# The front of a linear attention in another order: decays from rounded columns, one table set, keys ahead of values

### Which function is being tuned?

```python
qkv_conv = silu(conv4(hidden @ W_qkv.T))          # causal depthwise convolution over 4 rows
q, k, v = split(qkv_conv)                          # 16, 16 and 32 heads of 128
q = l2norm(q) / sqrt(128); k = l2norm(k)
g = -exp(A_log) * softplus(hidden @ W_a.T + dt_bias)
beta = sigmoid(hidden @ W_b.T)

def step(state, xs):
    q_t, k_t, v_t, g_t, beta_t = xs
    state = state * exp(g_t)[..., None, None]
    kv_mem = einsum('bhvk,bhk->bhv', state, k_t)
    delta = (v_t - kv_mem) * beta_t[..., None]
    state = state + einsum('bhk,bhv->bhvk', k_t, delta)
    return state, einsum('bhvk,bhk->bhv', state, q_t)
```

### What does the change do?

The decays' projection reads the rounded columns XH and XL with a rounded w_ab in three passes, and the last norm of the first feed-forward block no longer writes XT. ScalarE loads one table set that has Exp, Ln, Abs and Copy at the start of the block; beta is made as 1/(1+exp(-x)) with a reciprocal on VectorE. In the front the convolution of the keys, the turn of the decays and the SiLU of keys and queries are ahead of the values' work, five of the seven identity copies move behind the convolutions, the unit keys are ahead of the scans, and the turn of the values is behind the keys' products. For head 0, the keys' products of the second sequence go to banks XB.

```diff
--- before.py
+++ after.py
@@ -656,7 +656,7 @@
                     split(i + 2)
                 high(i)
             if out is None:
-                norm.scalar(nc, act, tail_banks, XT, XH, 0)
+                norm.scalar(nc, act, tail_banks, None, XH, 0)
         @block.vector
         def _(dve):
@@ -775,14 +775,15 @@
-    def __init__(self, ctx, nc, c, XT, w_ab, ab_rows, bank, spare, nbeta, NT, scratch):
-        self.nc, self.c, self.XT, self.bank, self.nbeta, self.NT = nc, c, XT, bank, nbeta, NT
+    def __init__(self, ctx, nc, c, XH, XL, w_ab, ab_rows, bank, spare, nbeta, NT, scratch):
+        self.nc, self.c, self.XH, self.XL, self.bank, self.nbeta, self.NT = nc, c, XH, XL, bank, nbeta, NT
+        self.wH, self.wL = (ctx.enter_context(nc.sbuf_tensor("w_ab_" + k, [P, 2, 64], F32R)) for k in ("high", "low"))
         self.tmp = spare[:, 0, 0:3 * NT * 32].rearrange("p (k t h) -> p k t h", k=3, t=NT)
         self.cols = spare[:, 1, 0:NT * 32]
         self.turned = ctx.enter_context(nc.sbuf_tensor("decay_rows", [P, P], F32))
         self.w, self.row = w_ab, ab_rows
         self.scratch, self.s_scratch = scratch
-        self.s = {k: ctx.enter_context(nc.semaphore("s_ab_" + k)) for k in ("projected", "scalar", "vector", "turned", "kept")}
+        self.s = {k: ctx.enter_context(nc.semaphore("s_ab_" + k)) for k in ("w_high", "w_low", "projected", "scalar", "vector", "turned", "kept")}
     def sync_store(self, sp):
@@ -793,15 +794,25 @@
     def tensor_project(self, pe):
         for tile in range(self.NT):
-            for kk in range(2):
-                last = self.nc.tensor.matmul(self.bank[:, 0, tile * 64:tile * 64 + 64], self.XT[:, kk, tile * P:tile * P + P],
-                                             self.w[:, kk, :], start=kk == 0, stop=kk == 1)
+            for k, (x, w) in enumerate(((self.XH, self.wH), (self.XL, self.wH), (self.XH, self.wL))):
+                if tile == 0 and k in (0, 2):
+                    pe.wait_ge(self.s["w_low" if k else "w_high"], 1)
+                for kk in range(2):
+                    last = self.nc.tensor.matmul(self.bank[:, 0, tile * 64:tile * 64 + 64], x[:, kk, tile * P:tile * P + P],
+                                                 w[:, kk, :], start=k == 0 and kk == 0, stop=k == 2 and kk == 1)
         last.then_inc(self.s["projected"], 1)
     def tensor_turn(self, pe):
-        pe.wait_ge(self.s["scalar"], 5)
+        pe.wait_ge(self.s["scalar"], 6)
         self.nc.tensor.transpose(self.bank[:, 1, 0:P], self.cols, self.c["ident"][:, :]).then_inc(self.s["turned"], 1)
+
+    def scalar_weights(self, act):
+
+        a, s = self.nc.scalar, self.s
+        a.preload_act_table_set("natural_log_exp_and_others")
+        a.activation(self.wH[:, :, :], self.w[:, :, :], ACT.Copy).then_inc(s["w_high"], 1)
+        a.activation(self.row[:, 2, :], self.row[:, 1, :], ACT.Exp).then_inc(s["scalar"], 1)
     def scalar_exp(self, act):
@@ -809,15 +820,14 @@
         z, ex = self.tmp[:, 0, :, :], self.tmp[:, 1, :, :]
         act.wait_ge(s["vector"], 2)
         a.activation(ex, z, ACT.Abs).then_inc(s["scalar"], 1)
-        act.wait_ge(s["scalar"], 1)
+        act.wait_ge(s["scalar"], 2)
         a.activation(ex, ex, ACT.Exp, scale=-1.0).then_inc(s["scalar"], 1)
-        a.activation(self.row[:, 2, :], self.row[:, 1, :], ACT.Exp).then_inc(s["scalar"], 1)
     def scalar_log(self, act):
         a, s = self.nc.scalar, self.s
         ex, ln = self.tmp[:, 1, :, :], self.tmp[:, 2, :, :]
-        act.wait_ge(s["scalar"], 2)
+        act.wait_ge(s["scalar"], 3)
         a.activation(ln, ex, ACT.Ln, bias=self.c["one"][:, 0:1]).then_inc(s["scalar"], 1)
     def scalar_decays(self, act):
@@ -829,11 +839,18 @@
         a.activation(self.cols.rearrange("p (t h) -> p t h", t=self.NT), ex, ACT.Exp, scale=-1.0).then_inc(s["scalar"], 1)
     def scalar_beta(self, act):
-        self.nc.scalar.activation(self.tmp[:, 2, :, :], self.nbeta[:, :, :], ACT.Sigmoid).then_inc(self.s["scalar"], 1)
+
+        act.wait_ge(self.s["vector"], 2)
+        self.nc.scalar.activation(self.nbeta[:, :, :], self.nbeta[:, :, :], ACT.Exp, scale=-1.0).then_inc(self.s["scalar"], 1)
     def scalar_rows(self, act):
         act.wait_ge(self.s["turned"], 1)
         self.nc.scalar.activation(self.turned[:, :], self.bank[:, 1, 0:P], ACT.Copy).then_inc(self.s["kept"], 1)
+
+    def vector_weights(self, dve):
+
+        dve.wait_ge(self.s["w_high"], 1)
+        self.nc.vector.tensor_tensor(self.wL[:, :, :], self.w[:, :, :], self.wH[:, :, :], ALU.subtract).then_inc(self.s["w_low"], 1)
     def vector_inputs(self, dve):
@@ -856,8 +873,10 @@
         v, s, tmp = self.nc.vector, self.s, self.tmp
-        dve.wait_ge(s["scalar"], 6)
-        v.tensor_scalar(self.nbeta[:, :, :], tmp[:, 2, :, :], -1.0, None, ALU.mult).then_inc(s["vector"], 1)
+        dve.wait_ge(s["scalar"], 5)
+        v.tensor_scalar(self.nbeta[:, :, :], self.nbeta[:, :, :], 1.0, -1.0, ALU.add, ALU.mult).then_inc(s["vector"], 1)
+        dve.wait_ge(s["vector"], 5)
+        v.reciprocal(self.nbeta[:, :, :], self.nbeta[:, :, :]).then_inc(s["vector"], 1)
 def linear_attention(nc, c, X, XT, XH, XL, scratch, w_in, w_out, taps, first_loads, MP2, moves, NH, NP):
@@ -923,7 +942,7 @@
         yT = XT
         yH, yL = sb("y_cols_high", [P, 2, 512], F32R), sb("y_cols_low", [P, 2, 512], F32R)
-        decays = Decays(ctx, nc, c, XT, w_ab, ab_rows, bank, sq, nbeta, NT, scratch)
+        decays = Decays(ctx, nc, c, XH, XL, w_ab, ab_rows, bank, sq, nbeta, NT, scratch)
         names = ("kqv_loaded taps_loaded0 taps_loaded1 z_loaded out_loaded out_high out_low y_high y_low kqv_high kqv_low z_high z_low cols proj conv_scaled conv_step conv_done silu_done "
                  "pair spread scanned sq_done ss_done norm_done rnorm rk_cast k_unit v_turned v_kept kk_done mp_done m16_done "
                  "seeded minus_i z_done zs_done y_ready y_masked t_first xt_ready x_kept t_kept w0a w0a_kept r1 r1_kept c1 "
@@ -938,6 +957,9 @@
         def rows_bank(h, half):
             return XB[half] if h == N - 1 else WB
+
+        def keys_bank(m, b, part):
+            return XB[part] if m == 0 and b else PB[K + part]
         narrow = [slice(k * 64, k * 64 + 64) for k in range(4)]
@@ -1012,7 +1034,7 @@
                     pool.wait_ge(s["scanned"], m * 4)
                 else:
-                    pool.wait_ge(decays.s["vector"], 5)
+                    pool.wait_ge(decays.s["vector"], 6)
                 g.tensor_copy(nbs[:, :, :].rearrange("p t (b j) -> p t b j", b=2),
                               nbeta[:, :, m * 2:m * 2 + 2].rearrange("p (b t) j -> p t b j", t=2)).then_inc(s["cols"], 1)
                 pool.wait_ge(s["cols"], m + 1)
@@ -1234,19 +1256,20 @@
                 a.activation(halves(flat(T16), lv, 1), packed(bank[:, XB[1], :], lv), ACT.Copy).then_inc(s["t_kept"], 1)
             def front():
+                decays.scalar_weights(act)
                 kqv_high(0)
                 decays.scalar_exp(act)
+                decays.scalar_log(act)
+                decays.scalar_beta(act)
                 scale_out(0, K)
-                decays.scalar_log(act)
+                decays.scalar_decays(act)
                 scale_out(0, Q)
-                decays.scalar_decays(act)
                 decays.scalar_rows(act)
-                scale_out(0, V0)
-                scale_out(0, V1)
-                decays.scalar_beta(act)
                 a.preload_act_table(ACT.Silu)
                 silu(0, K)
+                scale_out(0, V0)
                 silu(0, Q)
+                scale_out(0, V1)
                 for which in range(2):
                     norm_of(0, which)
                 silu(0, V0)
@@ -1343,7 +1366,7 @@
                     if m >= 3:
                         dve.wait_ge(s["o_done"], (m - 2) * 2)
                 for part in range(2):
-                    v.tensor_tensor(MP2[:, m % 3, 2 * b:2 * b + 2, part, :], bank[:, PB[K + part], 0:384].unsqueeze(1).to_broadcast([P, 2, 384]),
+                    v.tensor_tensor(MP2[:, m % 3, 2 * b:2 * b + 2, part, :], bank[:, keys_bank(m, b, part), 0:384].unsqueeze(1).to_broadcast([P, 2, 384]),
                                     D[:, 2 * b:2 * b + 2, :], ALU.mult).then_inc(s["mp_done"], 1)
             def factors(h):
@@ -1430,19 +1453,27 @@
             def front():
                 v.memset(seed[:, :, P:2 * P], 0.0)
-                for lv in range(LEVELS):
+                def identities(lv):
                     v.tensor_copy(Y16[:, lv, :, :].rearrange("p g (k t) -> p (g k) t", k=4), c["ident16"][:, :].unsqueeze(1).to_broadcast([P, 8, P]))
+
+                decays.vector_weights(dve)
+                identities(0)
+                identities(1)
                 decays.vector_inputs(dve)
-                for ct in range(4):
+                conv(0, K, 1)
+                decays.vector_logs(dve)
+                conv(0, K, 2)
+                conv(0, K, 3)
+                decays.vector_beta(dve)
```

(26 more changed lines are left out.)

### Where does the old version spend its time?

How to read it: one execution, slowest core, us unless ns; L and a number is a source line. 1 busy time by engine, 2 the same in 40 slices (tenths; PEclk the granted TensorE clock), 3 DMA queues, 4 the chain that set the end, 5 groups by cost and what they waited for, 6 DMA issues and landing times. The chain is left out here.

```text
span 792.3 us, 16027 instructions; the slowest of 8 cores (780.0 to 792.3 us)
## 1 busy us (share of the span) xinstructions
PE 700.9 (88%) x6177; PEld 603.9 (76%) x6177; DVE 590.4 (75%) x1100; ACT 441.8 (56%) x994; POOL 368.0 (46%) x362
## 2 busy tenths in 40 slices
PE   6995956589899999999999999999999988749996
PEld 4763845468788888888888888888888877737885
DVE  2683465587898998989989899898998953345554
ACT  2443426155776766676666767676576745315441
POOL 1332422234275574664745647556464453235540
PEclk9997976567999999999999999999999979968998
DMA  8700003214225044040340311302101000640000
GB/s 251 223 1 1 1 0 39 45 41 68 19 63 82 9 74 58 25 81 10 73 82 1 82 35 48 81 2 82 59 23 55 15 14 14 100 73 1 2 1 27
DMA packets 23259, 38.89 MB, mean 49 GB/s; under 512 B 4816, under 2 KB 11024, under 8 KB 22416
## 3 DMA queue, kind: packets, MB, share of 16 engines
q1 hardware_dynamic: 23184, 37.86, 22.6%
HBM read 37.26 MB, written 0.59 MB: 48 GB/s over the span
## 5 line engine op out<-in xcount | busy, mean ns | idle before, releaser
L1323 DVE SCALAR_TENSOR_TENSOR conv_out<-delta_banks,taps_head,conv_out 128x510 f32<-128x510 f32 (+2 forms) x192 | 139.4, 739 | 5.1 <-ACT conv_out L1138 3.1
L1400 DVE TENSOR_TENSOR y<-delta_banks,c_level 128x512 f16<-128x512 f32 x112 | 77.4, 691 | 29.7 <-PE delta_banks L1622 28.1
L1346 DVE TENSOR_TENSOR delta_matrices<-delta_banks,decay 128x768 f32<-128x768 f32 x64 | 58.3, 952 | 23.7 <-PE delta_banks L1571 22.4
L1054 POOL TENSOR_TENSOR y_cols_low<-XT,y_cols_high 128x1024 fp32r<-128x1024 f32 x14 | 33.1, 2367 | 80.1 <-ACT y_cols_high L1164 80.1
L1138 ACT ACTIVATE conv_out<-delta_banks,taps_head 128x512 f32<-128x512 f32 x64 | 43.6, 684 | 38.3 <-PE delta_banks L1532 38.3
L1229 ACT ACTIVATE x<-delta_banks 128x512 f16<-128x512 f32 x80 | 47.6, 595 | 30.4 <-PE delta_banks L1640 30.3
L1331 DVE TENSOR_TENSOR_SCAN decay<-decays_spread,decay_seeds 128x256 f32<-128x256 f32 x64 | 58.1, 908 | 4.4 <-DMA decays_spread<-decay_scratch 4.4
L1532 PE MATMUL delta_banks<-XT_high,w_kqv_high 128*128 128x512 f32 x128 | 57.1, 446 | 2.1 <-POOL w_kqv_low L1027 2.1
L1639 PEld LDWEIGHTS delta_banks<-y,t 128*128 128x128 f16 x640 | 45.6, 104 | 16.1 <-issue 9.7
L1639 PE MATMUL delta_banks<-y,t 128*128 128x64 f16 x640 | 52.8, 199 | 3.0 <-DVE y L1400 2.6
L1234 ACT ACTIVATE t<-delta_banks 128x512 f16<-128x512 f32 x80 | 48.1, 601 | 10.8 <-PE delta_banks L1640 10.8
(11 more groups left out here) (221 smaller groups left out, 2253.7 us busy)
## 6 DMA issues: line engine op xcount, KB each, us to landing
w_kqv_head<-in_w_in SPq DMA_DIRECT2D x16, 512.0 KB, 9.9
decays_spread<-decay_scratch SPq DMA_DIRECT2D x16, 512.0 KB, 8.5
w_z_head<-in_w_in SPq DMA_DIRECT2D x16, 256.0 KB, 4.4
w_out_head<-in_w_out SPq DMA_DIRECT2D x16, 256.0 KB, 7.2
up_words<-in_pg SPq DMA_DIRECT2D x1, 1024.0 KB, 9.7
up_words<-in_pu SPq DMA_DIRECT2D x1, 1024.0 KB, 12.7
up_words<-in_pd SPq DMA_DIRECT2D x1, 1024.0 KB, 15.2
delta_matrices<-in_sg SPq DMA_DIRECT2D x8, 128.0 KB, 5.8
```

The source lines that it names most:

```text
L1323: v.scalar_tensor_tensor(acc[:, :, lag:256], raw[:, :, 0:256 - lag], cw[:, m % 2, ct, 3 - lag:4 - lag], acc[:, :, lag:256], ALU.mult, ALU. ...
L1346: v.tensor_tensor(MP2[:, m % 3, 2 * b:2 * b + 2, part, :], bank[:, PB[K + part], 0:384].unsqueeze(1).to_broadcast([P, 2, 384]), D[:, 2 * b ...
L1400: v.tensor_tensor(Y16[:, lv, :, :].rearrange("p g (b two s) -> p g b two s", two=2, s=1 << lv)[:, :, :, 0, :], bank[:, YB, :].rearrange("p ...
```

### How long did it take before?

| what | value |
|---|---|
| median of 3 executions | 791.28 us (790.29 to 791.49) |
| span of the profiled execution, slowest core (core 4) | 792.3 us |
| spans of the 8 cores in it | 780.0 to 792.3 us |
| mean granted TensorE clock of core 4 | 0.915 |
| PE, PEld, DVE busy | 700.9, 603.9, 590.4 us (88%, 76%, 75%) |
| ACT, POOL busy | 441.8, 368.0 us (56%, 46%) |
| front of the linear attention on core 4 | from 115.2 us to the first level at 154.89 us |

### What happened to the run time?

Run time went down by 1.1%.

The changed kernel takes 783.25 us (median of 4 executions, 779.92 to 787.05), the kernel before 791.38 us (median of 4 executions, 790.29 to 796.75; the first three alone gave 791.28). The ratio is 0.9894, with a 95% interval of 0.9856 to 0.9931: 5.5 to 11.4 us faster. Its profiled execution spans 778.2 us on the slowest core, with all eight cores between 773.1 and 778.2. Some executions of any of these kernels are slower, with a lower granted clock on the cores of one half of the chip (cores 0 to 3 or 4 to 7), and every time and ratio here leaves them out.

A forecast was written before the change was run, and what follows sets the result against it. The prediction took the decays' chain in the front of about 38 us as the bound; 6.7 us of keys' waits and unit keys plus 1.7 us of earlier row copy gave 8.4 us at full price: 782.9 us, range 779.5 to 787.5.

The forecast's parts named there:

- Where the end is set: Front of about 38 us before the first step: no engine full, the chain through decays, store and spread sets the end.
- The keys' waits, 6.7 us: Before head 0's first level: VectorE's two waits of 3.02 us and 0.66 us of unit keys vanish, 6.7 us.
- The row copy, 1.7 us earlier: In the decays' chain: earlier block start, fewer table loads and a shorter queue bring the row copy 1.7 us forward.
- the estimate of 3.5 to 5.5: Decays' projection in the front: 24 narrow matmuls in place of 3.65 us, estimated at 3.5 to 5.5 us.
- The spread should keep its 12.1 us: Between row copy and first scan: the time stays 12.1 us, so an earlier copy moves the scans equally.
- Full price: Behind head 0's first level: everything hangs behind it, so the whole 8.4 us reaches the kernel's end.
- The way to the other side: First steps: TensorE's granted clock rises later, takes back 8.4 us and more, ending near 793 us; slower given 0.03.
- The sum: Whole front: 6.7 us from the keys' waits and unit keys plus 1.7 from the row copy, 8.4 us.

### Why was the prediction near in time and off in its terms?

The front of the linear attention ends with the first level of head 0's triangular solve. Its decays are turned, copied to rows (the row copy), stored, and read back over all partitions (the spread), and from these VectorE makes its scans. The main cause of the measured gain is the keys' part: the second keys' products of head 0 have banks of their own and the unit keys are made before the scans, so both rounds of keys' products are over when VectorE has done its scans and comes to the products with the decays. Done alone it brings head 0's first level 4.6 us forward (mean of eight cores); the decays' part alone (rounded columns, one table set, the other order of convolutions and SiLUs) brings 1.0 us, and both together 6.6 us. This is shown for the front. The time of the keys' part alone, 788.27 us against 794.19, is too uncertain to show it by itself (ratio 0.9786 to 1.0012).

*Where the end is set.* The prediction took the chain through the decays, their store and their spread over the partitions as what sets the front, about 38 us long; on core 4 it is 39.7 us, from 115.2 to 154.89. On all cores of the kernel before and of the changed one the first scan starts when the spread lands. But on three cores of the kernel before (0 to 2) the scans did not hold up what follows: the unit keys waited 0.5 to 1.3 us longer for the norm of the keys. In kernels where the spread came early, VectorE's own work set the first scan, at 27.3 us in the changed kernel's order.

*The keys' waits, 6.7 us.* The prediction added two waits of 3.02 us before the products with the decays and 0.66 us of unit keys, read on core 4. All three are gone on that core, and from first scan to level it took 6.6 us less; on the mean of the cores 6.3. The keys' products did not run wholly beside a wait, as was said: VectorE copied identities first, waited 1.0 us for the spread on core 4 of the changed kernel, and the second round ended beside the scans. The own banks alone, taken back out of the changed kernel, cost 3.1 us. On other cores the waits were shorter: on four cores of the kernel before (1, 3, 5 and 7) the second round ran at a granted clock of 1.00 in place of 0.50, and the wait behind it was 1.67 us. Core 1 before:

```profile
151.76 1.82 DVE L1346 TENSOR_TENSOR delta_matrices<-delta_banks,decay 128x768 f32<-128x768 f32 x2 [1.67 <-PE delta_banks L1571]
```

*The row copy, 1.7 us earlier.* It came 1.3 us earlier (18.1 to 16.8 us from the turn of the last norm). The three rounded passes take 5.33 us in place of 3.65, near the top of the estimate of 3.5 to 5.5, and wait for the table load. With the plain projection put back and all else changed, the copy came another 1.0 us sooner, so this part of the change costs time in the front. How the rest of the gain divides among the table set and the new order was not separated.

*"The spread should keep its 12.1 us": this step failed.* The 12.1 us from row copy to first scan were read from one core. From row copy to first scan, the eight cores of the kernel before needed 9.0 to 12.9 us, 11.0 on the mean; in the changed kernel 11.2 to 12.4, mean 12.0. So the earlier copy moved the mean first scan by only 0.3 us (29.1 to 28.8). What stretches the spread is a 512 KB weight load issued 0.4 us behind it by every core. With that load issued ahead of the store, the spread landed in 5.5 us on the mean in place of 8.8, and the front fell by another 1.5 us. Whether the delay comes from the core's own load or from those of the other cores was not separated. The Trainium skill (DMA: Bandwidth & Descriptors, Two DMAs through the same engine are not ordered) says that the descriptors of one queue of one DMA engine start in order but are pipelined. No run here shows the order; the run with the moved load shows that with the loads issued right behind the spreads these took 3.4 us more on the mean.

*Full price.* The prediction let the whole saving reach the end. In the profiles the first three steps together take 93.1 us before and 93.3 after (31.4, 29.6, 32.1 against 31.1, 29.6, 32.6), and the fourth takes 32.1 in both: little is given back here. It was not so in every kernel: with the keys' part alone these three steps gave back 1.3 of 4.6 us, and with the load ahead of the spread all of the further 1.5 us. At the end of the third step the changed kernel is 6.4 us ahead, the keys' part alone 3.4 and the decays' part alone 0.6, so together the two parts bring more there than the 4.0 us of the two alone. The front's 6.6 us lies inside the measured 5.5 to 11.4 us. What lies above it in the median, 1.5 us, was in no term of the prediction. In the profiled executions the mean span fell by 10.7 us (786.9 to 776.2): 1.2 us ahead of the front, 6.6 in it, 3.1 behind the fourth step (507.5 us before, 504.4 after), and 0.2 lost in between. Whether the change or chance makes what lies outside the front was not settled; the decays' part alone also ran 2.4 to 6.0 us faster with a front only 1.0 us shorter.

*The way to the other side.* The granted clock of the first steps could have taken the gain back. In the first step it did not: the clock was 0.71 on the mean of the cores before and 0.72 after (0.62 and 0.69 on core 4). In the third step it took a little: 0.95 on three cores of the changed kernel, which needed 33.4 us there, where every core before had 1.00 and 32.1 us. This is 0.5 us of the mean. With the load ahead of the spread six cores had 0.95 in the third step, and the first step ran at 0.69 and took 32.0 us. What makes the clock differ from core to core was not tested. With the shared banks put back into the changed kernel the first step took 33.4 us on the mean in place of 31.1: 1.4 us of it is a later start of the next head's projection, and the rest goes with a clock of 0.68.

*The sum.* 8.4 us was forecast and 8.1 us measured between the medians. On core 4 the front fell by 8.45 us: 1.3 by the row copy, 0.5 by the spread, which landed a little sooner there, and 6.6 behind the first scan. On the mean of the cores it fell by 6.6: 1.3 by the row copy and 6.3 behind the first scan, less 1.0 because the spread took longer. The sum was that of the core with the longest front, read as if all were like it, and that the time came out so near to it is in part luck, as 1.5 us of it came from outside the front.

### What carries over to other kernels?

Before a front is summed up, read its waits on all cores: the spread's landing differed by 3.8 us between the cores of one run and by 1.2 us in another, and a term read on the slowest core was too large for the others. Work that does not need the late operand goes ahead of the wait, and products that wait only for a bank to be read get their own bank where one is free (3.1 us here for two spare banks). A transfer on the critical path should have no large one issued right behind it, if the large one can go in front; but follow such a gain past the front, as the 1.5 us won in this way were gone three steps later.

### What did the runs show of the hardware?

A rounded matmul of 64 columns is no bargain. At the 1.2 GHz level (granted clock 0.50 over both stretches), 8 plain float32 matmuls of 64 columns took 3.65 us, 0.46 us each, and 24 rounded ones 5.33 us, 0.22 us each. Three rounded passes (0.67 us) so cost more than one plain matmul. The trace shows each plain matmul as two records, each with a weight load of 128 columns (x16 for the 8), and each rounded one as one record with one such load. The Trainium skill (FP8 and Floating Point Precision, TensorE Precision Notes) counts four passes through the array for true float32; by that, three rounded ones would be the cheaper way. These traces disagree at this width: the plain matmul costs about two rounded ones.

A switch of the activation table cost its load and little else. In the kernel before, the Abs ended at 121.57 us, the load ran from 121.59 to 122.87 and the Exp began at 122.88, as in the rows of core 4:

```profile
121.26 0.31 ACT L811 ACTIVATE qk_squares<-qk_squares 128x128 f32<-128x128 f32 x1 [4.97 <-DVE neg_beta_all L844]
...
121.59 1.28 ACT L813 ACT_TABLE_LOAD   x1
...
122.88 0.31 ACT L813 ACTIVATE qk_squares<-qk_squares 128x128 f32<-128x128 f32 x1
```

The Trainium skill (ScalarE: Activation LUTs, What ACT_TABLE_LOAD costs) states 1283 ns for the load, with which the trace agrees, and about 1380 ns of drain besides for every switch, which this trace does not show. Its advice in the same page (Table sets: the hidden batching unit), one set that has both exp and ln, holds: one load replaces the three for Exp, Ln and Exp again. The changed front has two loads where the one before had five; the sigmoid's load went because beta no longer uses a sigmoid.

The same read of 512 KB over all partitions (the spread of head 0) landed between 4.8 and 10.7 us after its issue, in profiles of kernels that differ only around it.
